# An xLSTM and mixture-of-experts layer on eight cores: moved memsets, moved polynomial terms, a new order, products of ones

### What does this kernel compute?

```python
x = x + mlstm(layernorm(x), ctx, ctx)   # 4 heads: gates, cumulated log forget gates, decay matrix D,
                                        # (q k^T * D) / normalizer @ v, norm of each head
x = x + ffn(layernorm(x))               # layer norm, a dense branch gelu(xn @ abel_w + b),
                                        # 8 experts of which the 2 best count: gelu(xn @ ew1) @ ew2,
                                        # then three rotations expm(gens[i]), a gate mixes both branches
```

### Which lines change?

The terms of degree 1 of two polynomials are computed on VectorE in one instruction each, and no longer on GpSimd in two. GpSimd's memsets, the one of the 128 x 2048 upper half of `xbd` among them, stand at the head of its list. All engines have a new order of steps in the opening and in the first two tiles. TensorE gets 24 more products of ones, 8 around the first transposes and gates and the others from there to `exponents(1)`; those called `warm_on` write another bank, after the first `ct`. Computation and data are otherwise the same.

```diff
-            def series_scale(i):
-                pool.wait_ge(s_gens, 16)
-                link.mark(("scaled", i), g.tensor_scalar(poly[:, i], ga, COEFF[GROUP * i + 1] / COEFF[GROUP * i], None,
-                                                         ALU.mult))
-            def series_start(i):
-                pool.wait_ge(s_first, 16)
-                link.need(("scaled", i))
-                g.tensor_tensor(poly[:, i], poly[:, i], ident[:, :].unsqueeze(1).broadcast_to([P, NROT, P]), ALU.add
-                                ).then_inc(s_poly_g, 1)
...
+            empty_gates(0)
             half_root()
+            empty_mask()
+            empty_rows()
+            scan_rows()
+            empty_heads()
             query_rstd_first()
-            empty_gates(0)
-            scan_rows()
+            fixed_delta(0)
+            empty_gates(1)
             fixed_beta(0)
-            empty_mask()
-            fixed_delta(0)
-            series_scale(0)
-            empty_gates(1)
-            series_scale(1)
             fixed_delta(1)
+            weights_low(0)
             fixed_beta(1)
-            empty_heads()
-            empty_rows()
-            series_start(1)
-            weights_low(0)
-            series_start(0)
             weights_low(1)
...
             def series_term(i, k):
-                if k > 1:
-                    dve.wait_ge(s_exp_t, k - 1)
                 if k == 1:
                     dve.wait_ge(s_gens, 16)
-                elif k == 2 and i < GROUPS - 1:
-                    dve.wait_ge(s_poly_g, 2 - i)
+                    dve.wait_ge(s_first, 16)
                 else:
-                    dve.wait_ge(s_poly_v, k - 1 if i == GROUPS - 1 else GROUP + 2 * (GROUPS - 2 - i))
+                    dve.wait_ge(s_exp_t, k - 1)
+                    dve.wait_ge(s_poly[i], k - 1)
...
+            series_term(1, 1)
+            series_term(0, 1)
             log_gates(0)
             gate_sums(0)
...
-            def warm_up(products, bank):
+            def warm_up(products):
                 pe.wait_ge(s_warm, 1)
                 for _ in range(products):
-                    m.matmul(pb[:, bank, 0:P], warm[:, :], warm[:, :], start=True, stop=True)
+                    m.matmul(pb[:, 3, 0:P], warm[:, :], warm[:, :], start=True, stop=True)
+            def warm_on(products):
+                pe.wait_ge(s_ct, 1)
+                for _ in range(products):
+                    m.matmul(pa[:, 1, 0:P], warm[:, :], warm[:, :], start=True, stop=True)
...
-            warm_up(WARM_UPS, 3)
+            warm_up(WARM_UPS)
+            warm_up(4)
             transposes(0)
+            warm_up(2)
             gates(0)
+            warm_up(2)
             gates_t(0)
+            each(exp_powers)
+            warm_up(1)
+            scores(0)
             causal(0)
-            scores(0)
-            each(exp_powers)
-            warm_up(1, 3)
             exponents(0)
+            transposes(1)
+            warm_up(1)
+            transposes(2)
             least_normalizer(0)
-            transposes(1)
+            gates(1)
             values(0)
-            transposes(2)
-            gates(1)
             transposes(3)
+            warm_on(1)
+            warm_up(1)
+            warm_on(1)
             gates(2)
+            warm_up(2)
             gates(3)
+            warm_on(3)
             gates_t(1)
+            warm_on(3)
             each(exp_powers_3)
             causal(1)
-            each(exp_join, 1)
+            warm_on(2)
             least_normalizer(1)
+            warm_on(1)
             norm_t(0)
             causal(2)
+            warm_on(1)
             exponents(1)
             logits(0)
             exponents(2)
+            scores(1)
             hidden(0, 0, 0)
             causal(3)
-            scores(1)
+            each(exp_join, 1)
             exponents(3)
```

More of the change, by code:

```diff
@@ L281, in build @@
         s_exp_u = sem("s_exp_u")
-        s_poly_g = sem("s_poly_g")
-        s_poly_v = sem("s_poly_v")
+        s_poly = [sem(f"s_poly{i}") for i in range(GROUPS)]
         s_rot_ps = sem("s_rot_ps")
@@ L552, in empty_rows @@
                 g.memset(b2r[:, :, :], 0.0).then_inc(s_empty_rows, 1)
+            empty_gates(0)
             half_root()
+            empty_mask()
+            empty_rows()
+            scan_rows()
+            empty_heads()
             query_rstd_first()
-            empty_gates(0)
-            scan_rows()
+            fixed_delta(0)
+            empty_gates(1)
             fixed_beta(0)
-            empty_mask()
-            fixed_delta(0)
-            series_scale(0)
-            empty_gates(1)
-            series_scale(1)
             fixed_delta(1)
+            weights_low(0)
             fixed_beta(1)
-            empty_heads()
-            empty_rows()
-            series_start(1)
-            weights_low(0)
-            series_start(0)
             weights_low(1)
+            base_scale(0)
+            base_sum(0)
             weights_low(2)
             weights_low(3)
+            expert_shares(0)
+            expert_weights(0)
+            head_rstd(1)
             weights_low(4)
[L575 to L582, removed]
             normed_heads(1)
             residual(1)
+            weights_low(5)
+            weights_low(6)
+            norm_rstd(1)
             weights_low(7)
-            norm_rstd(1)
             base_scale(1)
+            abel_sum(0)
+            base_sum(1)
             norm_low(1)
-            base_sum(1)
+            head_rstd(2)
+            normed_heads(2)
             expert_shares(1)
             expert_weights(1)
-            head_rstd(2)
-            abel_sum(0)
-            normed_heads(2)
+            gate_abel(0)
             residual(2)
             norm_rstd(2)
+            gate_abel(1)
+            base_scale(2)
+            base_sum(2)
             abel_sum(1)
-            base_scale(2)
-            gate_abel(1)
             norm_low(2)
-            base_sum(2)
             head_rstd(3)
@@ L789, in _ @@
             query_heads(0, 2)
+            causal_mask()
             query_heads(0, 3)
-            causal_mask()
             gate_size(0)
@@ L797, in _ @@
             query_rstd_later()
+            transposed(1)
             decay(0)
-            transposed(1)
             least_normalizer(0)
-            query_heads(1, 0)
+            exp_power(0)
             transposed(2)
-            exp_power(0)
-            query_heads(1, 1)
             transposed(3)
             weights_high(0)
+            exp_transposed(0)
+            query_heads(1, 0)
             head_squares(0)
-            exp_transposed(0)
+            query_heads(1, 1)
             head_log(0)
@@ L811, in _ @@
             query_heads(1, 2)
-            query_heads(1, 3)
             gate_size(1)
@@ L815, in _ @@
             softplus(1)
-            weights_high(1)
-            weights_high(2)
-            exp_power(1)
+            query_heads(1, 3)
             norm_log(0)
-            exp_transposed(1)
             norm_rstd(0)
             gate_rows_of(1)
-            gate_rows_of(2)
+            exp_power(1)
             least_normalizer(1)
             norm_t(0)
+            gate_rows_of(2)
+            weights_high(1)
             query_heads(2, 0)
-            query_heads(2, 1)
+            exp_transposed(1)
+            weights_high(2)
             decay(1)
-            weights_high(3)
             gate_rows_of(3)
-            query_heads(2, 2)
             decay(2)
             decay(3)
-            query_heads(2, 3)
+            gelu(0, 0, 0)
+            query_heads(2, 1)
+            gelu(0, 0, 1)
+            weights_high(3)
             weights_high(4)
[L836 to L839, removed]
+            gelu(0, 1, 0)
+            query_heads(2, 2)
             route(0)
-            gelu(0, 1, 0)
             gelu(0, 1, 1)
@@ L844, in _ @@
             head_squares(1)
+            query_heads(2, 3)
+            gelu(0, 2, 0)
+            query_heads(3, 0)
+            weights_high(5)
+            query_heads(3, 1)
             weights_high(6)
-            weights_t(0)
-            gelu(0, 2, 0)
+            weights_high(7)
             gelu(0, 2, 1)
             gelu(0, 3, 0)
+            gelu(0, 3, 1)
+            weights_t(0)
             square_transposed(0)
-            gelu(0, 3, 1)
-            weights_high(7)
             gelu(0, 4, 0)
@@ L855, in _ @@
             gelu(0, 5, 0)
-            query_heads(3, 1)
             square_transposed(1)
             gelu(0, 5, 1)
+            norm_t(1)
             gelu(0, 6, 0)
-            query_heads(3, 2)
[L861 to L865, removed]
-            query_heads(3, 3)
[L867 to L875, removed]
+            gelu(0, 6, 1)
+            square_transposed(2)
+            gelu(0, 7, 0)
+            gelu(0, 7, 1)
+            head_squares(2)
+            gelu(1, 0, 0)
+            gelu(1, 0, 1)
+            query_heads(3, 2)
+            square_transposed(3)
```

(226 more changed lines are left out.)

### What does the profiler show before the change?

One profiled execution on the slowest core, in us unless ns is written; L12 is line 12 of the kernel. 1 busy time (PEld: TensorE's weight loads), 2 busy tenths in 40 slices (PEclk: granted clock), 3 DMA queues, 4 the chain that ended last, 5 costly groups with the idle time before them and its releaser, 6 DMA issues. The chain is left out here.

```text
span 115.5 us, 2522 instructions; the slowest of 8 cores (112.6 to 115.5 us)
## 1 busy us (share of the span) xinstructions
PE 104.7 (91%) x793; PEld 93.0 (81%) x793; DVE 79.0 (68%) x306; ACT 61.9 (54%) x165; POOL 46.8 (41%) x94
## 2 busy tenths in 40 slices
PE   6978969796399998999999999999999999999970
PEld 6965739694164568999899898999999999999950
DVE  5637939899937579587559559768956559525653
ACT  4073345846275298365873633476762856626530
POOL 1337200079912026986250195491676900340000
PEclk9999999557855999999999999999999999999999
DMA  2789998100000000000000000000010000100011
GB/s 74 202 211 321 306 296 302 45 0 0 0 3 0 0 0 6 3 0 0 6 0 3 0 0 6 0 0 0 6 48 0 0 3 6 45 0 0 0 45 45
DMA packets 2476, 5.72 MB, mean 50 GB/s; under 512 B 352, under 2 KB 1440, under 8 KB 2208
## 3 DMA queue, kind: packets, MB, share of 16 engines
q1 hardware_dynamic: 2464, 5.57, 15.9%
HBM read 5.05 MB, written 0.52 MB: 48 GB/s over the span
## 5 line engine op out<-in xcount | busy, mean ns | idle before, releaser
L760 ACT ACTIVATE hT<-pb,prm 128x256 f32<-128x256 f32 x64 | 27.6, 470 | 16.3 <-PE pb L1771 12.4
L1785 PE MATMUL pb<-w2s,hT 128*128 128x128 f32 x252 | 33.1, 275 | 0.0
L1785 PEld LDWEIGHTS pb<-w2s,hT 128*128 128x128 f32 x252 | 30.6, 191 | 0.2 <-issue 0.2
L1769 PE MATMUL pb<-xnh,w1l 128*128 128x256 f32 x64 | 22.6, 353 | 0.6 <-ACT hT L760 0.4
L1282 DVE SCALAR_TENSOR_TENSOR acc<-pb,wr,acc 128x128 f32<-128x128 f32 x55 | 16.8, 345 | 9.0 <-PE pb L1785 8.8
L1771 PE MATMUL pb<-xnh,w1h 128*128 128x256 f32 x64 | 18.1, 282 | 0.0
L1770 PE MATMUL pb<-xnl,w1h 128*128 128x256 f32 x64 | 18.0, 282 | 0.0
L1769 PEld LDWEIGHTS pb<-xnh,w1l 128*128 128x128 f32 x64 | 12.3, 192 | 2.0 <-issue 1.4
L1770 PEld LDWEIGHTS pb<-xnl,w1h 128*128 128x128 f32 x64 | 12.3, 192 | 0.8 <-issue 0.8
L1771 PEld LDWEIGHTS pb<-xnh,w1h 128*128 128x128 f32 x64 | 12.2, 190 | 0.0
L510 POOL TENSOR_TENSOR w1l<-w1f,w1h 128x256 fp32r<-128x256 f32 x8 | 6.2, 781 | 8.4 <-ACT w1h L716 8.4
(11 more groups left out here) (222 smaller groups left out, 228.8 us busy)
## 6 DMA issues: line engine op xcount, KB each, us to landing
w1f<-in_w SPq DMA_DIRECT2D x1, 1024.0 KB, 10.6
w2s<-in_w SPq DMA_DIRECT2D x1, 1024.0 KB, 14.2
vbd<-in_ctx_v SPq DMA_DIRECT2D x1, 792.0 KB, 12.7
xs<-in_x SPq DMA_DIRECT2D x1, 384.0 KB, 5.0
gmat<-in_gens SPq DMA_DIRECT2D x1, 384.0 KB, 5.8
cT<-in_ctx_t SPq DMA_DIRECT2D x1, 384.0 KB, 7.8
out<-res SPq DMA_DIRECT2D x3, 128.0 KB, 1.7
prm<-in_params SPq DMA_DIRECT2D x1, 287.0 KB, 11.9
```

The source lines that it names most:

```text
L760: a.activation(hT[:, e % 2, f, :], pb[:, f, 0:T], ACT.Gelu, bias=b1[:, HF * e + f:HF * e + f + 1]).then_inc(s_h, 1)
L1769: m.matmul(bank, w1l[:, e, cols], xnh[:, par, :], start=True, stop=False)
L1785: ins = m.matmul(output_bank(t, e, c), hT[:, e % 2, f, P * c:P * c + P], w2s[:, HF * e + f, :], start=(f == 0), stop=(f == HF - 1))
```

### What were the times without the change?

| | |
|---|---|
| time, median of 3 runs | 117.76 us |
| time of the profiled execution | 117.4 us |
| span of the profiled core (core 1, the longest) | 115.5 us |
| spans of the eight cores | 112.6 to 115.5 us |
| mean granted TensorE clock of the cores | 0.907 to 0.941 |
| TensorE busy | 104.7 us (91% of the span) |
| VectorE, ScalarE, GpSimd busy | 79.0, 61.9, 46.8 us |

### What was expected?

Bound from 20 to 38 us by chains of small steps through all engines and a TensorE at about half clock; 117.76 - 3.5 (clock) - 2.0 (GpSimd) + 1.0 (costs) gave about 113.3 us, range 109.8 to 117.3 us.

### Faster or slower?

The kernel now needs 4.3% less time.

The kernel with the change takes 112.32 us (median of 4 runs) against 117.72 us before, 5.4 us less. The ratio is 0.957 with a 95% interval of 0.946 to 0.968, or 4.3% less; it leaves out runs in a second, slower state, and so is not the ratio of these medians. A second series of 6 runs on another occasion gave 111.91 us against 116.52 us, 4.6 us less, and again a ratio of 0.957 (0.952 to 0.963). The profiled execution took 111.43 us; the spans of its cores are 108.4 to 109.7 us, their mean granted clocks 0.984 to 1.000.

A forecast was written before the change was run, and what follows sets the result against it.

The forecast's parts named there:

- The time falls by as much as the first expert product comes earlier.: From 38 us on TensorE is nearly always busy at full clock, its work unchanged; only an earlier first expert product saves time.
- The clock, 3.5 us: TensorE, 20 to 38 us: 5.9 us too much at low clock; products of ones holding the clock win 3.5 us.
- GpSimd, 2.0 us: Variance and normalization, slow beside GpSimd's large memset and the work behind it: moving the memset ahead wins 2.0 of 2.5 us.
- The cost of the added products, 1.0 us: Four more products ahead of the first transposes, 0.8 us counted of up to 1.9; with VectorE's first terms 1.0 us.
- 0.2 us for the first terms: Two first terms of the polynomials, now on VectorE, add about 0.2 us.

### Why was the prediction right, and where its terms were not?

**The main cause.** The opening up to the first expert product is 5.2 us shorter (34.9 to 29.7 us, medians of the eight cores of one execution each), and everything behind it takes 79.2 us as before. Two starts cut this opening: that of the residual sum of tile 0 and that of its second normalization on VectorE. Of the 5.2 us, 3.0 lie between the two (5.4 to 2.4 us), 1.6 between the normalization and the first expert product (6.63 to 5.05 us), and 0.5 ahead of the residual. The 3.0 us come from VectorE's steps, which no longer stand beside work of GpSimd or behind a step of the polynomials: with GpSimd's part alone (the memsets at the head of its list, the first terms on VectorE) they need 4.06 us there, with the new order as well 2.36. The 1.6 us go with TensorE's clock, 0.50 to 0.78 between 26 and 32 us before and 1.00 after: with nothing but the products of ones added, this stretch took 4.9 us on the four cores whose clock stayed at 1.00 there, against 6.3 to 6.7 before. No part gives the whole: the products of ones alone gave 1.8%, GpSimd's part alone 2.2%, both with the steps in the old order 2.7%, everything but the products 2.4%, and the whole change 4.3%.

**"The time falls by as much as the first expert product comes earlier."** Right: in the profiled executions it comes 5.2 us earlier and the median span of the cores is 5.15 us less; the time fell by 5.4 us in the first series and 4.6 us in the second.

**The clock, 3.5 us.** The mechanism is right, the size was too large. The granted clock between 20 and 26 us was 0.50 to 0.64 on the cores of the kernel before and 0.72 to 1.00 after. The Trainium skill, "TensorE: Matmul & The Clock Gate", Part 1, says that the throttled state is the default and that activity releases it; the trace agrees, with 1.00 in nearly all stretches of the kernel after. But put alone into the kernel before, the products gave 2.1 us, and taken out of the kernel after they cost about 2 us. I had counted 3.5 of 5.9 us as lying on the path; the runs put about 2 there. The products are also not the only way to the clock: with GpSimd's part alone it came back to 0.86 to 1.00 between 26 and 32 us on six cores, and the way from the normalization to the first expert product fell from 6.3 to 6.7 us to 4.06 us without them. Part of the gain also lay earlier than I looked: without the products the residual of the kernel after comes at 23.6 us, with them at 22.3 and 22.7 in two executions, and the clock of the first 14 us is 0.78 to 0.88 without and 1.00 with them.

**GpSimd, 2.0 us.** The mechanism is right: the variance fell from 1.62 to 0.14 us and the normalization from 1.71 to 0.60, and both were on the chain. GpSimd's part alone gave 2.6 us, but that it comes near my 2.0 is in part luck: between the residual and the normalization, where I had put the gain, it won 0.8 to 1.4 us, and the rest lies behind, where the clock came back sooner. Putting the memsets back into the kernel after lengthened the stretch between residual and normalization by 0.9 us. What I missed is that moving the memset lets the next work in GpSimd's list move up into the same hole: three low parts of the weights, beside which the scan took 0.76 us for 0.29 and the variance 0.39. The new order removes that too, as ScalarE supplies those weights later: GpSimd then stands idle for 6.2 us. The Trainium skill, "GPSIMD Engine Reference", Key points, says that GpSimd shares its SBUF interfaces with VectorE, with contention for VectorE's instructions in a two-port mode or with two SBUF inputs. The scan agrees with the second case, since it reads two tensors from SBUF and took 0.76 us for 0.29; the variance and the normalization read one tensor from SBUF, so only the first case could cover them, and no run here shows the mode that they ran in.

**The new order, no term at all.** This is what the sum lacked. I wrote it from the clock, GpSimd and the cost of the products, and left the order out. On top of the other two it is worth 1.7 us (113.59 against 111.91 us on one chip). By the traces it lies between the residual and the normalization, 4.06 to 2.36 us: GpSimd's weights come later, so that two scans and the variance no longer stand beside them, and a polynomial step of 0.53 us no longer stands ahead of the normalization in VectorE's list. TensorE's list changed too, without a gain at the first expert product. In the old order the join of the polynomials stood ahead of the norm's transposes and waited 2.06 us for ScalarE's copy; in the new one these transposes come 0.69 us behind the start of the normalization for 1.88, but the scores of tile 1 (1.02 us) stand ahead of the first expert product in place of the join, and it comes 4.83 us behind the normalization for 4.76. How the 1.7 us divide between the engines' lists was not tried.

**Why the parts don't add up.** The products and GpSimd's part shorten the same stretch, from the normalization to the first expert product: 6.3 to 6.7 us before, 4.9 us on four cores and 6.0 on four with the products alone, 4.06 us on six cores with GpSimd's part alone, 4.76 us (median) with both. With both in the old order, the products won 0.7 us ahead of the normalization (27.6 to 26.9 us, one execution each) and lost as much behind it, where they stood behind the join and ahead of the norm's transposes (1.88 us from the normalization for 1.11 without them). So the ratio only went from 0.978 to 0.973, within the intervals, while in the new order the products gave 1.9%.

**The cost of the added products, 1.0 us.** The start was delayed about as I counted: tile 0's transposes began at 5.84 to 7.11 us on the eight cores, against 5.55 to 6.07 before. But no net cost is seen in the kernel after: its residual comes 0.1 to 0.5 us earlier than before in two executions, and taking the products out makes it slower. The 0.2 us for the first terms were not measured by themselves.

So the forecast of 113.3 us came close to 112.3 us in part by luck: a clock term too large, a term for the order that was missing and a cost that did not arise offset one another.

### What carries over to other kernels?

When an engine whose work slows another's steps is relieved of one task, look at what is next in its list: it moves up into the same place, and the collision stays until its supply is moved too. Filler products can't fill a wait that stands ahead of them in the queue, and they delay what follows it: behind the join that waited 2.06 us, they put the norm's transposes 1.88 us behind the normalization, for 1.11 without them. Parts of a change that shorten one chain should be priced together, since they can win the same stretch: here 1.8% and 2.2% made 2.7%. And the order, worth nothing on top of GpSimd's part alone (0.978 to 0.976), was worth 1.6% with the clock held: without the products it won 1.6 us ahead of the normalization (4.06 to 2.47 us) and lost 1.3 us behind it (4.06 to 5.38 us, medians), where the clock between 20 and 26 us was 0.50 to 0.64 and the scores of tile 1 stood in the way.

A number that fits does not show that its term was right. GpSimd's part alone gave 2.6 us for 2.0 counted, but most of it on another stretch; the landmarks on the chain told them apart.

### What did the runs show of the hardware?

A small VectorE instruction beside memsets of GpSimd is not slowed in proportion to its size, it looks held: a 128x2 variance that takes 0.14 us took 1.62 us before the change and 1.18 us with the memset put back, and in both it ended within 0.05 us of the end of one of GpSimd's memsets: of the second in the row with the memset put back (26.63 and 26.61 us), and before of the third, on core 1 at 27.32 us, where this row ends at 27.29 us:

```profile
26.98 0.31 POOL L552 MEMSET b2r<- 128x258 f32 x1
```

Two memsets, one on each engine, did not hold each other: at the start of the kernel after, VectorE's of 128x2048 took 1.76 us and GpSimd's 1.80 us side by side, as long as each took in the kernel before, where they stood apart.

The granted clock that the windows give can miss a slow stretch at the very start: on the longest core of the kernel before it reads 1.00 for the first 14 us, while the products with the gate weights follow one another there at 0.43 us (7.15 and 7.58 us) and at 0.22 us later (18.91 and 19.13 us). The steps between like instructions are the surer sign.
